# Two 64-row fp32 matmuls per pair unit instead of four fp32r matmuls on a high/low split

### What does this kernel compute?

```python
e = jnp.stack([tbl_0[ids[:, 0]], ..., tbl_31[ids[:, 31]]], axis=1)   # 2048 x 32 x 64
...
z = jnp.sum(x, axis=-1)
xi = x[:, II, :]
xj = x[:, JJ, :]
outer = jnp.einsum('bpd,pde,bpe->bp', xi, kernels, xj)
return jnp.concatenate([z, outer], axis=1)
...
h = jnp.concatenate([z, dense_ctx], axis=1)                # 2048 x 544
h = jnp.maximum(h @ W_top1 + b_top1, 0.0)                  # 512 columns
h = jnp.maximum(h @ W_top2 + b_top2, 0.0)                  # 256 columns
y = h @ W_top3
```

### Which lines change?

Stage 1 drops the split: a unit is now two plain fp32 matmuls, one on rows 0 to 63 and one on rows 64 to 127, each 64 rows by 128 columns by 512 samples, into the two banks. A turned pair of features (`x_sb`, 20 slots) is used as it is. The diagonal unit's second left feature is 2m + 1 in place of 2m, with the matrix transposed where the order of i and j needs it. The pair matrices are loaded once into `k_sb` and stay there. The four chunks are one unrolled list, in which the first six turns of a chunk stand among the last units of the chunk before. The sums of the embeddings and the dense numbers are turned as full 128-row tiles by transposes, so the last K block of the network has 128 rows, not 48. The arithmetic of `stage2`, the multiply and the gathers is as it was.

```diff
-KBLOCK = 4
-KBLOCKS = KGROUPS // KBLOCK
-KCOLS = KBLOCK * P
-KSLOTS = 4
+KBLOCK = 8
+KBLOCKS = NU // KBLOCK
+K_AHEAD = 3
 GSLOTS = 4
-XSLOTS = 4
+XSLOTS = 20
...
+EXTRA_AT = NU - 8
+
+
+TURN_FIRST = {0: 1, 1: 2, 3: 3, 6: 4, 10: 5, 15: 6, 21: 7, 29: 8, 37: 9, 44: 10, 50: 11, 57: 12, 63: 13, 70: 14, 76: 15}
+TURN_NEXT = {83: 0, 90: 1, 96: 2, 103: 3, 117: 4, 122: 5}
+TURN_REST = {0: 6, 5: 7, 10: 8, 16: 9, 24: 10, 32: 11, 42: 12, 52: 13, 64: 14, 78: 15}
...
+def program_order():
+
+
+    order = [("turn", 0), ("sum z", 0)]
+    for u in range(CHUNKS * NU):
+        c, at = divmod(u, NU)
+        if c > 0 and at in MLP_AT:
+            order.append(("mlp", (c - 1, MLP_AT[at])))
+        if c == 0 and at in TURN_FIRST:
+            order += [("turn", TURN_FIRST[at]), ("sum z", TURN_FIRST[at])]
+        if c + 1 < CHUNKS and at in TURN_NEXT:
+            n = (c + 1) * PAIRS + TURN_NEXT[at]
+            order += [("turn", n), ("sum z", n)]
+        if c > 0 and at in TURN_REST:
+            n = c * PAIRS + TURN_REST[at]
+            order += [("turn", n), ("sum z", n)]
         order.append(("unit", u))
         if u % 2 == 1 and u >= 3:
             order.append(("sum", (u - 3) // 2))
-        if u % 2:
-            if first:
-                order += K_BEHIND.get(u, [])
-            for _ in range(STEPS_FIRST if first else STEPS_LATER):
-                if steps:
-                    order.append(steps.pop(0))
-        if u == EXTRA_AT:
-            order += steps + [("extra", 0)]
-            steps.clear()
+        if at == EXTRA_AT:
+            order.append(("extra", c))
+    order.append(("sum", CHUNKS * NB - 1))
+    order += [("mlp", (CHUNKS - 1, step)) for step in MLP_STEPS]
     return order
...
-        x_hi = sb("x_hi", [P, LEFT, CHUNK], F32R)
-        x_lo = sb("x_lo", [P, LEFT, CHUNK], F32R)
-        x_pair = sb("x_pair", [P, XSLOTS, CHUNK])
+        k_sb = sb("k_sb", [P, NU, P])
+        x_sb = sb("x_sb", [P, XSLOTS, CHUNK])
         x_rows = sb("x_rows", [P, GSLOTS, TILES, 2 * D])
-        k_ring = sb("k_ring", [P, KSLOTS, KCOLS], F32R)
         product = sb("product", [P, PSLOTS, 2, CHUNK])
...
+        extra_sb = sb("extra_sb", [P, 2, TILES, P])
...
+            def load_k(b):
+                sp.dma_start(k_sb[:, b * KBLOCK:(b + 1) * KBLOCK, :],
+                             kw[:, b * KBLOCK * P:(b + 1) * KBLOCK * P]).then_inc(k_in[b], 16)
+
...
+            for b in range(K_AHEAD, KBLOCKS):
+                sp.wait_ge(t_ready, (b - K_AHEAD) * KBLOCK + 1)
+                load_k(b)
...
+            for n in range(CHUNKS * PAIRS):
+                c, m = divmod(n, PAIRS)
+                if m == 0 and c < 2:
+                    pool.wait_ge(ids_in[c], 16)
+                if n >= GSLOTS:
+                    pool.wait_ge(turned, n - GSLOTS + 1)
+                    pool.wait_ge(z_summed, n - GSLOTS + 1)
+                for f in (2 * m, 2 * m + 1):
+                    for t in range(TILES):
+                        at = f * TILES + t
+                        lanes = (f % 2) * D
+                        nc.gpsimd.indirect_dma_start(
+                            x_rows[:, n % GSLOTS, t, lanes:lanes + D], None, tables[f],
+                            bass.IndirectOffsetOnAxis(ap=ids_sb[:, c, at:at + 1], axis=0),
...
+            def psum_free(event):
+
+                before = SLOT[event][1]
+                if before is None:
+                    return
+                if before[0] == "unit":
+                    pe.wait_ge(product_ready, before[1] + 1)
...
-            def stage1(u):
-                m, a = UNITS[u]
-                slot = slot_free(("unit", u))
-                if a == m:
-                    wait(pe, x_ready, c, LEFT, 2 * m + 1)
-                elif a == m - 1:
-                    wait(pe, x_ready, c, LEFT, 2 * m)
-                for g, left in enumerate(unit_lefts(u)):
-                    b, at = divmod(2 * u + g, KBLOCK)
-                    if at == 0:
-                        if first:
-                            pe.wait_ge(k_filled, b + 1)
-                        else:
-                            wait(pe, k_loaded[b % KSLOTS], c - 1, 16 * (KBLOCKS // KSLOTS),
-                                 16 * (b // KSLOTS + 1))
-                    weights = k_ring[:, b % KSLOTS, at * P:(at + 1) * P]
-                    bank = ps_t[:, 2 * slot + g, :]
-                    pe.matmul(bank, weights, x_hi[:, left, :], start=True, stop=False)
-                    ins = pe.matmul(bank, weights, x_lo[:, left, :], start=False, stop=True)
-                ins.then_inc(t_ready, 1)
...
+            def turn_bank_free(event):
+
+                turns, extras = turned_before(event)
+                if turns:
+                    pe.wait_ge(x_ready, turns)
+                if extras:
+                    pe.wait_ge(extra_copied, extras)
+
+            def turn(n):
+                pe.wait_ge(gathered[n % GSLOTS], GATHERED * (n // GSLOTS + 1))
+                turn_bank_free(("turn", n))
...
+            def turn_extra(c):
+                pe.wait_ge(dense_in[c % 2], 16 * (c // 2 + 1))
+                pe.wait_ge(z_summed, PAIRS * (c + 1))
+                turn_bank_free(("extra", c))
+                for t in range(TILES):
+                    ins = pe.transpose(ps_x[:, t * P:(t + 1) * P], extra_sb[:, c % 2, t, :], ident[:])
+                ins.then_inc(extra_turned, 1)
...
+                m, a = UNITS[at]
+                slot = SLOT[("unit", u)][0]
+                psum_free(("unit", u))
+                if a in (0, m):
+                    pe.wait_ge(x_ready, c * PAIRS + m + 1)
+                if c == 0 and at % KBLOCK == 0:
+                    pe.wait_ge(k_in[at // KBLOCK], 16)
+                for g, left in enumerate(unit_lefts(at)):
+                    rows = slice(g * D, (g + 1) * D)
+                    ins = pe.matmul(ps_t[:, 2 * slot + g, :], k_sb[rows, at, :],
+                                    x_sb[rows, (c * PAIRS + left // 2) % XSLOTS, :], start=True, stop=True)
+                ins.then_inc(t_ready, 1)
+
+            def stage2(n):
+                pe.wait_ge(product_ready, 2 * n + 2)
+                bank, at = divmod(2 * n, ZUNITS)
+                if at == 0 and bank:
+                    pe.wait_ge(z_copied, bank)
+                pair = at // 2
+                for k in range(4):
+                    ins = pe.matmul(ps_z[32 * k:32 * k + 32, :], selector[:, 30 - 2 * pair:62 - 2 * pair],
+                                    product[:, (2 * n + k // 2) % PSLOTS, k % 2, :],
+                                    start=(pair == 0), stop=(pair == ZUNITS // 2 - 1))
+                ins.then_inc(sums_done, 1)
+
+            def mlp(c, step):
+                slot = 2 * SLOT[("mlp", (c, step))][0]
+                psum_free(("mlp", (c, step)))
+                if c == 0 and step == "h1 first":
...
+            def multiply(u):
+                c, at = divmod(u, NU)
+                m, a = UNITS[at]
+                dve.wait_ge(t_ready, u + 1)
+                if a in (0, m):
+                    dve.wait_ge(x_ready, c * PAIRS + m + 1)
+                if u >= PSLOTS:
+                    dve.wait_ge(sums_done, (u - PSLOTS) // 2 + 1)
+                slot = 2 * SLOT[("unit", u)][0]
+                x = c * PAIRS + m
+                if a < m:
+                    right = x_sb[:, x % XSLOTS:x % XSLOTS + 1, :].to_broadcast([P, 2, CHUNK])
+                else:
+                    right = x_sb[:, (x - 1) % XSLOTS:(x - 1) % XSLOTS + 2, :]
+                dve.tensor_tensor(product[:, u % PSLOTS, :, :], ps_t[:, slot:slot + 2, :], right,
+                                  ALU.mult).then_inc(product_ready, 1)
...
+            def copy_x(n):
+                act.wait_ge(turned, n + 1)
+                if n >= XSLOTS:
+                    c, m = divmod(n - XSLOTS, PAIRS)
+                    act.wait_ge(product_ready, c * NU + last_unit(m) + 1)
+                act.copy(x_sb[:, n % XSLOTS, :], ps_x[:]).then_inc(x_ready, 1)
```

More of the change, by code:

```diff
@@ L164, in chunk_order, with turned_before, program @@
             order.append(("sum", (u - 3) // 2))
-        if u % 2:
-            if first:
-                order += K_BEHIND.get(u, [])
-            for _ in range(STEPS_FIRST if first else STEPS_LATER):
-                if steps:
-                    order.append(steps.pop(0))
-        if u == EXTRA_AT:
-            order += steps + [("extra", 0)]
-            steps.clear()
-    return order
[L177 to L190, removed]
+        if at == EXTRA_AT:
+            order.append(("extra", c))
+    order.append(("sum", CHUNKS * NB - 1))
+    order += [("mlp", (CHUNKS - 1, step)) for step in MLP_STEPS]
+    return order
+ORDER = program_order()
+USERS = [e for e in ORDER if e[0] in ("unit", "mlp")]
+SLOT = {e: (n % TSLOTS, USERS[n - TSLOTS] if n >= TSLOTS else None) for n, e in enumerate(USERS)}
+def turned_before(event):
+    before = ORDER[:ORDER.index(event)]
```

(161 more changed lines are left out.)

324 lines of the change are left out of this document (42 added, 282 removed).

### What did one profiled run look like?

The page is one execution under the profiler, slowest core; times in us unless marked ns, Lnnn a source line. Parts: engine busy times, 40 slices in busy tenths (PEclk is TensorE's granted clock), DMA queues, the critical chain, the costliest instruction groups (busy, mean ns, idle before and its releaser), DMA issues.

```text
span 987.0 us, 14071 instructions
## 1 busy us (share of the span) xinstructions
PE 929.8 (94%) x4624; PEld 480.4 (49%) x4624; DVE 741.1 (75%) x735; ACT 394.8 (40%) x645; POOL 503.4 (51%) x526
## 2 busy tenths in 40 slices
PE   0279999999999999999899999999999999999999
PEld 0145555555455555555444555555544555555543
DVE  1368999998648999887645999887754899888750
ACT  4378877875474433110075532310046533210001
POOL 6777777007777774047077777007437777300000
PEclk9979999999999999999999999999999999999999
DMA  6224454344323443234212444334312344323300
GB/s 181 47 69 132 147 172 137 125 138 137 90 48 102 111 112 104 85 101 114 81 34 70 111 112 112 87 90 111 101 46 58 101 112 111 101 86 86 86 22 0
DMA packets 60029, 95.49 MB, mean 97 GB/s; under 512 B 13620, under 2 KB 14132, under 8 KB 59960
## 3 DMA queue, kind: packets, MB, share of 16 engines
q1 hardware_dynamic: 43312, 77.36, 25.5%
q0 software_dynamic: 16640, 17.20, 9.4%
q10 hardware_dynamic: 8, 0.01, 0.0%
HBM read 77.73 MB, written 16.79 MB: 96 GB/s over the span
## 4 chain that ended last, share of the span: by engine, by line
PE 91%; POOL 5%; issue 3%; DMA 1%; DVEq 0%; ACT 0%; POOLq 0%; DVE 0%
PE ps_t L399 27%; PE ps_z L347 25%; PE ps_t L400 23%; PE ps_t L437 8%; POOL x_rows L311 5%; PE ps_x L362 3%; PE ps_t L445 3%; PE ps_t L451 1%; PE ps_x L408 0%; DMA x_rows<-tbl,ids_sb 0%; DMA ids_sb<-ids 0%; DVEq L192 0%; ACT h_sb L611 0%; POOL ident L333 0%; POOLq L306 0%
## 5 line engine op out<-in xcount | busy, mean ns | idle before, releaser
L507 DVE TENSOR_TENSOR product<-ps_t,x_pair 128x1024 f32<-128x1024 f32 x512 | 603.3, 1218 | 133.2 <-PE ps_t L400 128.9
L311 POOL DMA_INDIRECT x_rows<-tbl,ids_sb x512 | 497.1, 971 | 213.9 <-issue 152.7
L399 PE MATMUL ps_t<-x_hi,k_ring 128*128 128x512 f32 x1024 | 434.0, 424 | 0.0
L400 PE MATMUL ps_t<-x_lo,k_ring 128*128 128x512 f32 x1024 | 405.5, 396 | 0.0
L399 PEld LDWEIGHTS ps_t<-x_hi,k_ring 128*128 128x128 f32 x1024 | 194.3, 190 | 208.6 <-DVE product L507 109.7
L347 PE MATMUL ps_z<-product,selector 128*32 128x512 f32 x2048 | 273.7, 606 | 0.7 <-DVE product L507 0.6
L400 PEld LDWEIGHTS ps_t<-x_lo,k_ring 128*128 128x128 f32 x1024 | 194.9, 190 | 34.7 <-issue 0.7
L557 ACT CAST x_lo<-x_lo 64x512 fp32r<-64x512 f32 x124 | 76.6, 618 | 193.5 <-DVE x_lo L485 192.6
L485 DVE TENSOR_TENSOR x_lo<-x_pair,x_hi 64x512 fp32r<-64x512 f32 x124 | 85.0, 686 | 40.9 <-ACT x_hi L549 39.0
L362 PE MATMUL ps_x<-ident,x_rows 128*128 128x128 f32 x256 | 44.5, 300 | 54.3 <-DMA x_rows<-tbl,ids_sb 49.4
L544 ACT COPY x_pair<-ps_x 128x512 f32<-128x512 f32 x64 | 37.4, 584 | 139.7 <-PE ps_x L362 136.9
(11 more groups left out here) (23 smaller groups left out, 131.9 us busy)
## 6 DMA issues: line engine op xcount, KB each, us to landing
k_ring<-k_store SPq DMA_DIRECT2D x192, 256.0 KB
k_store<-k_ring SPq DMA_DIRECT2D x64, 256.0 KB, 2.5
h_sb<-kg SPq DMA_DIRECT2D x64, 128.0 KB, 3.1
x_rows<-tbl,ids_sb POOLq DMA_INDIRECT x512
w_sb<-w SPq DMA_DIRECT2D x1, 1280.0 KB, 6.9
w_sb<-w SPq DMA_DIRECT2D x1, 512.0 KB, 7.5
ids_sb<-ids POOLq DMA_DIRECT2D x4, 64.0 KB, 2.5
extra_sb<-dense POOLq DMA_DIRECT2D x4, 32.0 KB, 2.3
```

The costliest lines, as they stand in the source:

```text
L311: nc.gpsimd.indirect_dma_start(x_rows[:, m % GSLOTS, t, at:at + D], None, tables[f], bass.IndirectOffsetOnAxis(ap=ids_sb[:, n:n + 1], axis=0),
L399: pe.matmul(bank, weights, x_hi[:, left, :], start=True, stop=False)
L400: ins = pe.matmul(bank, weights, x_lo[:, left, :], start=False, stop=True)
L507: ins = dve.tensor_tensor(product[:, u % PSLOTS, :, :], ps_t[:, slot:slot + 2, :], right, ALU.mult)
```

### How long did it take before?

| what | before |
|---|---|
| time, median of 3 | 987.34 us (984.96 to 987.42) |
| span of the profiled execution | 987.0 us |
| PE busy | 929.8 us (94%) |
| PE weight loads busy | 480.4 us (49%) |
| VectorE busy | 741.1 us (75%) |
| ScalarE busy | 394.8 us (40%) |
| GpSimd busy | 503.4 us (51%) |
| DMA moved | 95.49 MB |
| granted TensorE clock by slices | 9 or more tenths, but 7 in the third of 40 slices |

### What happened to the run time?

Run time went down by 3.5%.

| what | before | after |
|---|---|---|
| time, median | 986.15 us (984.89 to 987.42, 4 runs) | 951.51 us (951.17 to 952.00, 4 runs) |
| ratio, 95% interval | | 0.965 (0.963 to 0.967) |
| span of the profiled execution | 987.0 us | 949.5 us |
| PE busy | 929.8 us | 905.9 us |
| PE weight loads busy | 480.4 us | 288.8 us |

The kernel became 3.5% faster. First the page of the kernel after: the span, the chain that ended last, the multiply and the matmuls of stage 1 (busy us, mean ns, then the engine's idle us before them and what ended most of it).

The account below looks back on a forecast made before the run. The prediction took TensorE, with 91% of the chain that ended last, to bound the kernel. Its terms summed as 987 - 28 - 7 = 952 us; it predicted 953 us, with 930 to 995 us to hold 8 times in 10.

Parts of the forecast that it names:

- The stream on TensorE sets the time: Whole kernel: TensorE has 91% of the chain that ended last; removed split, store and reloads are off the chain.
- this overlap: Stage 1: if two row tiles overlap as the sum's column tiles do, a unit is two passes, 0.86 to 0.92 us.
- 28 us for the units: Stage 1 behind the gather-bound start: two units take 1.9 us in place of 2.02 us, saving 28 us.
- 236 pairs: About 236 of the 256 pairs of units lie behind the gather-bound start and gain 0.12 us each.
- 7 us at the chunk boundaries: Three chunk boundaries: turns made ahead remove 7 us of the 49.4 us spent waiting for gathered rows.
- the switch between units and sum: Each pair in stage 1: switches to and from the sum cost some 0.15 us, counted in the 1.9 us.
- The network and the tail stay as they are: Network and end of the run: no change in time claimed.
- their 42 us of waits: Start of the run: about 42 us of waits for gathered rows lie before 49 us and stay.
- The way to the other side: Stage 1: row tiles do not overlap, a pair gains 1.4 us, near 1,340 us; slower by over 0.3% had 0.26.
- The case of 1,040 us: Stage 1: half of the overlap lost only at the ends of each pair, about 1,040 us; no chance of its own.

### Why the prediction came out right

**The stream on TensorE sets the time: right, and shown.** The prediction took the chain's 91% on TensorE as the bound and called the removed splits, stores and reloads free. With the matmuls of stage 1 alone changed in the kernel before, and all of that side work left in, the kernel took 968.75 us against 986.83 us. That is the main cause of the 34.6 us: two units last 1.92 us in place of 2.04 us, 256 times, and the 512 units together 502.0 us in place of 531.0 us. It gives 18.1 us, as part of it goes back in the turns. The rest is the loops (5.9 us with the loops alone written out), the start and the network, each told below. With most of the side work put back, the kernel after was 7.4 us slower, 4.8 us of it through waits that the placing of that work made; so its removal is not the main source.

**Why a unit is shorter.** Four fp32r matmuls of 512 samples came 0.23 us apart. A plain fp32 matmul is two records in the trace (two passes, in the words of the prediction) 0.43 us apart, 0.86 us in all, so one alone is nearly as long as four of the others, and two in a row would lose. What makes the change pay is that the two stand on different rows of the array and run at once. With both on rows 0 to 63 the same pair of units took 3.62 us, not 1.92 us, and the kernel 1,392.8 us. The prediction had read this overlap off the sums, whose eight passes on four column tiles fitted in 1.00 us, and carried it over to row tiles. That step was the risky one, and it held. The Trainium skill has the same in "TensorEngine Tiling (Array Packing)", Key Properties: different tiles can load and multiply in parallel; the trace agrees, with eight passes in 1.92 us.
The Trainium skill, "FP8 and Floating Point Precision", TensorE Precision Notes, says that true fp32 takes four passes through the array. The trace shows two records of 0.43 us for each fp32 matmul against one of 0.23 us for fp32r, 3.7 times the length in all, which is near it; how four passes lie in two records no run shows.

**28 us for the units: right in size.** The distances between starts in the two traces add up to 29.0 us less, and to 30.9 us less where stage 1 changed alone. The two figures it was made of were both slightly off and cancelled: a pair behind a sum took 2.04 us, not 2.02 us, and the new one 1.92 us, not 1.9 us. Counting 236 pairs in place of 256 left 2.4 us out, and the new order takes some back, because 20 of its 64 turns stand between the two units of a pair: with 18 of them moved behind a sum the units took 498.5 us in place of 502.0 us.

**7 us at the chunk boundaries: the size near, the reason wrong.** The prediction took 7 us of waits for gathered rows to be at the boundaries. They are in chunk 0: the waits of 4.21, 1.24 and 1.80 us end at 58.4, 69.4 and 80.0 us. At two of the three boundaries PE stood for 2.53 and 2.34 us with no releaser in the profile. Behind the first gap the granted clock was 0.52 from 493 to 495 us (1.00 ahead of the gap), and only behind 496.5 us it was 1.00 again; behind the second gap it stayed at 1.00. Writing out the loops of the kernel before and changing nothing else gave 5.9 us, with no turn made ahead, and left no gap there. So the loop was what cost, and the turns ahead were not what paid. That the two figures are near each other is luck.

**Left out: 10.1 us given back in the turns.** A turn took 0.41 us among 128-row matmuls and takes 0.59 us among 64-row ones, 64 times; the same 10 us appeared when stage 1 alone was changed. At a change of form on the array the next weights come late. Not all of the 0.18 us need be the number of rows: the units before were also fp32r, and a turn ahead of the network's fp32 matmuls of 128 rows lasted 0.49 us (from 727.51 to 728.00 us in the kernel before). No run separates the two. 20 of the turns also stood inside a pair; moving 18 of them behind a sum gave 3.1 us more (948.39 us against 951.51 us). The Trainium skill states in "TensorEngine Tiling (Array Packing)", Key Properties, that "Mode switching requires drain"; the trace agrees, with weight loads 0.76 us behind the last one on both sides of a 48-row matmul among those of 128 rows and 0.24 us elsewhere in the same layer. The prediction priced the switch between units and sum, which it had in its rows, and did not look at the turns, which became a third form.

**Left out: 6 us gained by the padded block.** "The network and the tail stay as they are" was wrong. With the last K block back at 48 rows the kernel took 957.56 us against 951.51 us, so the zeros in those rows saved 6.1 us. By the distances between starts the network gained only 3.7 us in all. Part of it went back in the second layer, which lasted 7.06 us up to the start of the 64-row unit behind it, and 6.46 us up to a 128-row one before, in each of three chunks: 1.8 us. That is again a price of the new form of stage 1, and stands in the same way where stage 1 changed alone.

**Left out: 8.6 us gained at the start.** The prediction left the gathers alone and kept their 42 us of waits. But the first turn came at 14.5 us, not at 18.2 us, and behind it PE waited 5.0 us less until 85 us. The first gather started at 3.01 us instead of 5.54 us, since its indices are loaded by another queue and earlier; this is read from the traces and no run isolates it. Part of the rest is the quieter start: with copies, subtracts and 67 MB of loads put back over the whole run beside the chain, the pair of features turned at 64.3 us came at 67.3 us. Which of the three kinds of work does it isn't separated.

**The end.** The forecast of 953 us met 951.5 us. The terms that were left out nearly cancel: -8.6 at the start, -3.7 in the network, -1.7 in the turns of the extra features, which are now four transposes in place of eight matmul records, and +10.1 in the turns, -3.9 us in all. The forecast was good by its main term, and by luck in the rest.

**The way to the other side.** It said that tiles that don't overlap would give 1,340 us. That was well aimed in kind: the run without overlap is that case and took 1,392.8 us. A pair of units lasted 3.62 us there, 1.58 us more than the 2.04 us before, where 1.4 us had been set; that figure had left out the switches to and from the sum, which the prediction had put at 0.15 us. The case of 1,040 us, with half of the overlap lost at the ends of each pair, had no working, and the pairs of 1.92 us show nothing of it.

### What carries over to other kernels?

Count time on the array, not matmuls: four fp32r matmuls on a split by hand and two plain fp32 matmuls on separate halves of the rows need nearly the same time (2.04 and 1.92 us for two units here), and the second drops all the work around the split. When a matmul changes its form, list every other form beside it in the stream and price each change between them, and put the odd ones where there is a change already. A block of few rows among full ones is worth padding with zeros, as it was here, and a loop on TensorE can cost a gap each time it goes round, here 2.53 and 2.34 us, with a slow stretch behind one of the two.

### What did the runs show of the hardware?

- Zeros were cheaper than a smaller tile: cutting the last K block from 128 to 48 rows added 6.1 us over 16 such matmuls, 0.38 us for each, by two changes of form.
- At the end of a loop over chunks TensorE stood for 2.53 and 2.34 us. Behind the first gap the sum took 1.85 us in place of 1.00 us, at a granted clock of 0.52 (1.2 GHz) between 493 and 495 us, where it had been 1.00 (2.4 GHz) before the gap. Behind the second the clock stayed at 1.00 and the sum took 1.00 us. With the new stage 1 in the same loop, it stayed at 1.00 behind a gap of 1.97 us and was 0.50 behind one of 2.53 us.
- Side work beside the chain that brought ScalarE from 69.3 to 306.0 us busy, VectorE from 643.7 to 720.9 us and the DMA queues from 28.15 to 95.35 MB cost some 3 us through later gathers, and another 4.8 us because copies stood ahead of a needed one in ScalarE's queue.
- Eight records of fp32 matmuls on two separate halves of the rows took 1.92 us up to the next start, and 3.62 us with all of them on the same half.
